# Grouped-query attention: the sums of squares of the queries move from a VectorE reduction to ScalarE's accumulator, one head at a time

### What is the reference?

```python
def _qknorm(t, scale):
    norm = jax.lax.rsqrt(jnp.mean(t * t, axis=-1, keepdims=True) + EPS)
    return t * norm * scale
q = (x @ Wq.T).reshape(b, t, N_HEADS, HEAD_DIM).transpose(0, 2, 1, 3)
...
q = _qknorm(q, q_scale)
k = _qknorm(k, k_scale)
scores = jnp.einsum('bhtd,bhsd->bhts', q, k) * scale
...
attn = jax.nn.softmax(scores, axis=-1)
out = jnp.einsum('bhts,bhsd->bhtd', attn, v)
```

### What does the change do?

A query block's squares are made by four activations of 128 columns, one for each head, each with an accumulator output that gives the head's sum. They replace one activation of 512 columns and the reduction on VectorE. The copy that frees the bank still follows them. The semaphore between ScalarE and VectorE is gone; ScalarE waits instead until GpSimd has read the sums of the same block of the previous group.

```diff
             def copy_q(b, g, t):
                 bank = job_bank(b, g, TAKE_Q, t)
                 eng.wait_ge(job_ps, job(b, g, TAKE_Q, t) + 1)
-                after(eng, ssq_ready, (b * KVH + g) * TPS + t)
-                eng.activation(sqq[:, :], ps[:, bank, :], ACT.Square).then_inc(q_sq, 1)
+
+                after(eng, rs_ready, (b * KVH + g - 1) * TPS + t + 1)
+                for h in range(REP):
+                    ins = eng.activation(sqq[:, h * DH:(h + 1) * DH], ps[:, bank, h * DH:(h + 1) * DH], ACT.Square,
+                                         accum_out=ssq[:, 0, t * REP + h:t * REP + h + 1])
+                ins.then_inc(ssq_ready, 1)
                 eng.activation(qr[:, t % 2, :], ps[:, bank, :], ACT.Copy).then_inc(job_read, 1)
...
-
-            def sums_q(n, t):
-                eng.wait_ge(q_sq, n * TPS + t + 1)
-                eng.tensor_reduce(ssq[:, 0, t * REP:(t + 1) * REP], sqq[:, :].rearrange("p (h d) -> p h d", d=DH),
-                                  AX_X, ALU.add).then_inc(ssq_ready, 1)
...
-                                if what == TAKE_Q:
-                                    sums_q(n + 1, t)
...
-            for t in range(TPS):
-                sums_q(0, t)
```

More of the change, by code:

```diff
@@ L1507, in attention @@
         ssk_ready, ik_ready, kn_ready, v_lo_ready = (sem(n) for n in ("ssk_ready", "ik_ready", "kn_ready", "v_lo_ready"))
-        q_sq, ssq_ready, rs_ready = sem("q_sq"), sem("ssq_ready"), sem("rs_ready")
+        ssq_ready, rs_ready = sem("ssq_ready"), sem("rs_ready")
         s_ps, nb_ready, p_ready, pn_ready = sem("s_ps"), sem("nb_ready"), sem("p_ready"), sem("pn_ready")
```

### Where does the old version spend its time?

The page is one execution under the profiler, slowest core; times in us unless marked ns, Lnnn a source line. Parts: engine busy times, 40 slices in busy tenths (PEclk is TensorE's granted clock), DMA queues, the critical chain, the costliest instruction groups (busy, mean ns, idle before and its releaser), DMA issues. The chain is left out here.

```text
span 2920.1 us, 38987 instructions
## 1 busy us (share of the span) xinstructions
PE 2707.2 (93%) x13730; PEld 2093.1 (72%) x13730; DVE 1552.2 (53%) x2878; ACT 1188.1 (41%) x2345; POOL 789.6 (27%) x837
## 2 busy tenths in 40 slices
PE   7899998999699969999999999599999999999798
PEld 4665646656577759999999999477777777777454
DVE  5565656645544434444445554366666566666432
ACT  4333243332222134444445554355555455555211
POOL 0432414234044434444444543111111011110000
PEclk9999999999699989999999999799999999999899
DMA  5000000000200067777778886722322322320000
GB/s 211 1 1 1 1 0 0 0 1 1 75 29 29 30 179 211 197 177 211 196 179 228 243 227 164 240 85 102 116 73 102 107 83 102 116 73 30 30 29 29
DMA packets 139181, 285.11 MB, mean 98 GB/s; under 512 B 29580, under 2 KB 46732, under 8 KB 138988
## 3 DMA queue, kind: packets, MB, share of 16 engines
q1 hardware_dynamic: 108300, 219.17, 22.3%
q0 software_dynamic: 28608, 59.89, 10.4%
q10 hardware_dynamic: 2128, 4.19, 0.4%
HBM read 219.68 MB, written 66.88 MB: 98 GB/s over the span
## 5 line engine op out<-in xcount | busy, mean ns | idle before, releaser
L1361 PE MATMUL e_ps<-e_w_hi,e_x_hi 128*128 128x352 f32 x912 | 314.7, 345 | 0.0
L1362 PE MATMUL e_ps<-e_w_lo,e_x_hi 128*128 128x352 f32 x912 | 297.0, 326 | 0.0
L1363 PE MATMUL e_ps<-e_w_hi,e_x_lo 128*128 128x352 f32 x912 | 295.7, 324 | 0.0
L1668 ACT ACTIVATE t_pr<-t_ps,t_nb,t_rs 128x128 f32<-128x128 f32 (+3 forms) x256 | 156.8, 616 | 261.0 <-DVE t_nb L1785 260.9
L1188 POOL DMA_INDIRECT x_rows<-e_yo,e_idxa x114 | 182.7, 1603 | 32.2 <-POOL e_idxa L1187 32.2
L1919 PE MATMUL t_ps<-t_w_hi,t_x_hi 128*128 128x512 f32 (+1 forms) x512 | 181.9, 355 | 7.0 <-ACT t_qr L1633 5.4
L1979 PE MATMUL t_ps<-t_kT,t_qT 128*128 128x512 f32 (+3 forms) x512 | 177.4, 445 | 2.9 <-issue 2.9
L1240 ACT ACTIVATE e_x_hi<-e_ps 128x512 fp32r<-128x512 f32 x114 | 68.1, 597 | 267.8 <-PE e_ps L1355 267.8
L1361 PEld LDWEIGHTS e_ps<-e_w_hi,e_x_hi 128*128 128x128 f32 x912 | 173.6, 190 | 0.0
L1921 PE MATMUL t_ps<-t_w_hi,t_x_lo 128*128 128x512 f32 (+1 forms) x512 | 173.5, 339 | 0.0
L1920 PE MATMUL t_ps<-t_w_lo,t_x_hi 128*128 128x512 f32 (+1 forms) x512 | 173.4, 339 | 0.0
(11 more groups left out here) (311 smaller groups left out, 6743.8 us busy)
## 6 DMA issues: line engine op xcount, KB each, us to landing
t_w_hi<-att_hi SPq DMA_DIRECT2D x32, 1024.0 KB, 5.2
t_w_lo<-att_lo SPq DMA_DIRECT2D x32, 1024.0 KB, 7.5
e_raw_g<-in_w_gate SPq DMA_DIRECT2D x32, 704.0 KB, 4.1
e_raw_u<-in_w_up SPq DMA_DIRECT2D x32, 704.0 KB, 4.2
e_raw_d<-in_w_down SPq DMA_DIRECT2D x32, 512.0 KB, 4.2
e_a_raw<-in_w_att SPq DMA_DIRECT2D x16, 640.0 KB, 10.8
att_hi<-e_a_hi SPq DMA_DIRECT2D x16, 640.0 KB, 6.5
att_lo<-e_a_lo SPq DMA_DIRECT2D x16, 640.0 KB, 8.7
```

Source lines behind the costliest of these rows:

```text
L1361: eng.matmul(out, hi, w_hi[w][:, q, k, :], start=(k == 0), stop=False)
L1362: eng.matmul(out, hi, w_lo[w][:, q, k, :], start=False, stop=False)
L1363: mm = eng.matmul(out, lo, w_hi[w][:, q, k, :], start=False, stop=(k == ks - 1))
L1668: ins = eng.activation(pr[:, (g * NU + u) % PRS, k * w:(k + 1) * w], ps[:, (g * NU + u) % 2, k * w:(k + 1) * w], ACT.Exp, bias=nb[:, c:c + 1],
```

### How fast was the old version?

| | before |
|---|---|
| median of three runs | 2917.57 us |
| the profiled execution, its time | 2922.16 us |
| its span | 2920.1 us |
| TensorE busy | 2707.2 us (93%) |
| VectorE busy | 1552.2 us (53%) |
| ScalarE busy | 1188.1 us (41%) |
| 1960 to 2160 us: TensorE, VectorE, ScalarE busy | 196.59, 126.87, 105.63 us of 200 |
| granted clock of TensorE there | 1.00 |
| 64 reductions of squares (L1772) | 686 ns each |
| VectorE idle ahead of them, for ScalarE's squares | 88.7 us in all |
| 1890 to 2640 us: TensorE's waits for VectorE | 5.1 us for t_pT_lo, 2.4 us for t_xn, 0.7 us for t_kr |

### What was predicted before the run?

TensorE was taken to bound attention. Later query copies cost 8 us over 15 groups and 2.1 us in the first group, 10 us less some tenths for VectorE's relief: 2927.5 us, range 2921.5 to 2933 us.

### What happened to the run time?

The kernel needs nearly the same time, 0.48% more.

The changed kernel took 2934.42 us, the median of 5 runs (2928.46 to 2936.46), against 2917.57 us before. Run against run the ratio is 1.0048, with a 95% interval of 1.0033 to 1.0063. Of 2917.57 us that is 9.6 to 18.4 us more. The two profiled executions have spans of 2932.9 and 2920.1 us, 12.8 us apart.

A forecast was written before the change was run, and what follows sets the result against it.

The forecast's parts named there:

- VectorE's relief: In attention, VectorE loses 64 reductions of 686 ns and its waits for the squares; claimed off the path, worth some tenths.
- One costly place for each group, with no slack: TensorE's second query block projection waits for the first block's copy in the same bank; any delay is paid, 15 groups.
- step 4 to 5: TensorE projects a group's first query block in step 4, the second into the same bank in step 5.
- the 17 waits of weight loads: TensorE's weight loads waiting for the query copy before the change: taken as 15 groups plus two first-group jobs.
- The size of one delay: At a query block's copy: four squares take about 1.0 us instead of 0.47 us, so it comes 0.53 us later.
- The sum of these waits: Copy delays in attention: 8 us over 15 groups, plus 2.1 us in the first group's serial jobs.
- the copy's term: TensorE's added waiting for later query copies: 8 us over 15 groups and 2.1 us in the first group.
- The strongest way to the other side: VectorE's earlier work removes most of TensorE's 8.2 us of waits, copy moves less: 2911 us; faster by over 0.2%: 0.04.

### Why was the prediction right in direction and somewhat low?

**The main cause.** The changed kernel is slower because ScalarE holds the PSUM bank of a query block 0.53 us longer, and TensorE's next job needs that bank: it starts 0.52 to 0.57 us later at 18 of 19 such places, 9.8 us in all. The copy that frees the bank starts 1.0 us after the first square, where it was 0.47 us before the change. TensorE's matmuls wait 17.6 us for the copy, against 7.4 us. With the four squares alone, and VectorE's reduction left in, the kernel took 1.0044 times the time before, nearly the 1.0048 of the whole change. With only the first of each group's four blocks put back, the ratio fell to 1.0015, and with the copy moved ahead of the squares to 1.0011.

**That VectorE's relief is worth almost nothing.** Right, and even the tenths that the forecast took off for it are not seen. With the reduction gone and one square with a single accumulator on ScalarE (it leaves out the separate sums of the heads), the kernel was not faster but 1.0013 times as long, and TensorE's waits for VectorE's t_pT_lo and t_xn stayed at 12.1 and 2.4 us. VectorE waited 88.7 us for the squares in time it had to spare.

**One costly place for each group, with no slack.** The forecast had TensorE wait there in all 15 groups made inside the steps. Right for 14 of them. It was read from one group, at step 4 to 5, where the copy ended 0.02 us after the matmul ahead of it; the 17 waits of weight loads were the evidence that the other groups stand alike. Measured from the start of a matmul to that of the same matmul before, TensorE's delay grows there by 0.52 to 0.57 us in 14 groups. In the first of the 15 it grows by 0.06 us: the clock had just fallen, and the squares no longer stood behind an exponential. Between blocks 1 and 2, for which the forecast had over 2 us of slack, the copies' starts shift by next to nothing.

**The size of one delay.** Right: 0.53 us from the rows of the keys' squares (0.25 us each, against 0.47 us for the wide square), 0.53 us in the trace after. With one accumulator the copy came 0.10 us later, so four reads make about 0.4 us of it, and the split of one wide square into four narrow ones the other 0.13 us or so. The Trainium skill, "ScalarE: Activation LUTs", section "What ACT_TABLE_LOAD costs", gives an activation with immediate scale and bias 186 ns plus 0.833 ns for each column, less an overlap of some 93 ns with the next. The durations agree within 16 ns: 293 ns by it for 128 columns and 612 ns for 512, against 277 and 597 ns here. An estimate from it for the split alone would be 0.28 us, about twice what the trace leaves for it; the measurement decides.

**The sum of these waits.** Right: 15 groups and four serial jobs of the first group, 10.1 us forecast. The trace has 10.2 us more wait for the copy, and 9.8 us of delay by TensorE's starts.

**The total.** Low. The forecast was 2927.5 us, with a range up to 2933 us. The median of 2934.42 us lies 1.4 us above the range; the ratio of 1.0048 makes 14 us more of the 2917.57 us, or 2931.6 us, with an interval of 9.6 to 18.4 us more, and the profiled pair is 12.8 us apart. The step that failed is the end of the sum, "less some tenths for VectorE's relief": the relief gave nothing, and the corrections to the copy's term have the other sign. In the three groups that prepare rows TensorE waits for t_xn, the normalised rows, 3.1 us instead of 2.4:

```profile
PE t_ps L1908 <- DVE t_xn L1754: 3.1, 3, 1.1
```

That comes from ScalarE's half as well: with the four squares alone it was 3.1 us, with a single accumulator 2.4. The timelines of the first of these groups show the way: ScalarE makes a copy of the rows right behind the query block's copy, so it comes 0.52 us later too; VectorE waits for it, goes through three operations and reaches t_xn without the 0.58 us of slack that it had ahead of the second of them before. Against TensorE's own delay t_xn is 0.2 us later. The rest of the pair's difference is no wait. Before the first square the two executions are already 1.2 us apart, in stages that the change doesn't touch, and behind the last copy the changed one is 2.0 us the shorter. In attention the clock fell at other places, as the windows of both kernels show (window, us, busy us of PE, PEld, DVE, ACT, POOL, then PEclk, the granted clock, 1.00 being 2.4 GHz and 0.50 being 1.2 GHz). Before:

```profile
1900.00:1915.00 15.00, 14.91 (x76) 11.45 (x75) 8.52 (x20) 8.62 (x20) 2.41 (x4) 1.00 0.03 12
2215.00:2240.00 25.00, 23.27 (x114) 17.27 (x113) 17.77 (x45) 12.55 (x27) 4.83 (x8) 1.00 0.24 85
2300.00:2320.00 20.00, 17.07 (x92) 14.53 (x91) 8.02 (x20) 8.06 (x25) 1.20 (x2) 0.83 0.31 108
```

And after:

```profile
1900.00:1915.00 15.00, 14.86 (x67) 11.13 (x66) 7.51 (x21) 8.34 (x30) 2.41 (x4) 0.93 0.27 98
2215.00:2240.00 25.00, 22.12 (x96) 16.46 (x97) 14.05 (x39) 12.00 (x46) 4.82 (x8) 0.93 0.38 126
2310.00:2330.00 20.00, 16.99 (x96) 14.23 (x96) 7.96 (x22) 9.28 (x34) 1.21 (x2) 0.91 0.30 108
```

In the first two, the changed kernel has a fall to the lower level that the kernel before has not; in the third its fall is the shorter. TensorE's delay grows there by 1.7 us and by 1.6 us, and shrinks by 1.2 us. Together that makes 2.1 us, and with 9.8 us at the copies and 0.7 us at t_xn it is 12.5 of the 13.07 us by which the way from the first copy to the last grew. The first of these falls is in all four kernels that make four squares for three blocks or more, and in neither of the two with one wide square, so its 1.7 us may belong to the change; each was profiled once, and the runs don't settle it. The medians are 16.9 us apart and the profiled pair 12.8 us because the profiled execution of the kernel before, 2922.16 us, was 4.6 us above its median, and that of the changed one, 2935.25 us, 0.8 us above its own; what made the former long was not found.

**The strongest way to the other side.** It was that VectorE's earlier maxima bring the exponential, and so the copy, forward. Between the exponential and the copy of the step that matters they change nothing: the reduction stands behind the maxima of its own step, and the squares follow the exponential of step 4 at once in both traces, 0.67 us after its start before the change and 0.66 us after. And the kernel without the reduction, with a single accumulator, had no gain from it.

The Trainium skill, "Perfetto Trace Analysis", section "Optimization Strategy", says to take the engine in question, find the gaps between its slices, and see which semaphore ends them. This case's traces agree: the change lightened an engine that was 53% busy, and the gap that it widened on the 93% busy one was to be seen in the trace before, as 17 waits of weight loads for one ScalarE instruction.

### What carries over to other kernels?

An engine with more than half its time free (ScalarE was 41% busy) can still be the critical one at single places: what counts there is the work between the producer's last write to a buffer and the end of the read that frees it. Before work is moved onto such an engine, look for the instructions of the bounding engine that wait for it, and see whether the new work falls ahead of the release; if it does, it is paid at each of these places that has no slack, here 0.52 to 0.57 us at 18 of 19. Such a place showed up in the trace before as a weight load that waited even where the matmul hardly did (17 places against 5). Moving the release ahead of the new work saved most of the loss here (a ratio of 1.0011 against 1.0048), but TensorE then waited for copies that stood behind the squares, so it gave no gain over leaving the sums on VectorE.

### What did the runs show of the hardware that was not expected?

Reading the accumulator has its own instruction in the trace, of 0.19 to 0.23 us, but the next activation starts some 0.09 us after it does. Its price in a row of activations is that 0.09 to 0.10 us for each, whether the activation has 128 columns or 512.

The copy of a query block took 615 ns (the median of 64) after the narrow squares, and 594 ns after the wide one (591 ns with one accumulator). What adds these 20 ns was not looked into.

The same squares from SBUF are further apart than from PSUM: where they read the copy, they started 0.29 us apart (the median), and 0.25 us where they read the bank, with 0.20 and 0.16 us from the square to its accumulator read.

The granted clock fell for a short time early in attention, within the first steps of the first group, in the changed kernel and in the three others that make four squares for at least three of four blocks, and not in the kernel before or in the one with a single accumulator. From 1890 to 1910 us it was 0.91 in the four and 1.00 in the two. Each was profiled once. TensorE had been waiting for ScalarE between its serial jobs just before, longer than in the kernel before in three of the four; but with the copy first its starts gain 0.65 us there over the kernel before, and that kernel had the fall too. So the waits for the copy don't explain it, and its cause stays open.
